# Another order of the stages of a spectral tokenizer, attention and FFN layer, with block 2's tables held back by one wait

**Trace summary.** How to read it: one execution, slowest core, us unless ns; L and a number is a source line. 1 busy time by engine, 2 the same in 40 slices (tenths; PEclk the granted TensorE clock), 3 DMA queues, 4 the chain that set the end, 5 groups by cost and what they waited for, 6 DMA issues and landing times.

```text
span 594.5 us, 12482 instructions; the slowest of 8 cores (585.4 to 594.5 us)
## 1 busy us (share of the span) xinstructions
PE 473.1 (80%) x4788; PEld 357.1 (60%) x4788; DVE 337.6 (57%) x847; ACT 294.3 (50%) x820; POOL 232.0 (39%) x310
## 2 busy tenths in 40 slices
PE   0435555563277889998888998999999999999996
PEld 0334434452266777977567976578876777666663
DVE  1701625243178323573458788797755766478765
ACT  1112526153156423484344785556763666656763
POOL 2202424233131071014424147852155464456664
PEclk9995757555599879999897999999999999999999
DMA  8999999999679887489711002100000000000100
GB/s 234 323 339 333 327 337 329 337 309 334 210 232 338 279 276 268 160 296 301 247 40 36 2 19 54 55 1 2 2 2 0 36 2 1 7 32 0 37 2 36
DMA packets 23547, 91.78 MB, mean 154 GB/s; under 512 B 3840, under 2 KB 10368, under 8 KB 15168
## 3 DMA queue, kind: packets, MB, share of 16 engines
q1 hardware_dynamic: 16432, 74.73, 37.9%
q0 software_dynamic: 4240, 13.90, 7.0%
q10 hardware_dynamic: 2816, 2.36, 1.4%
HBM read 86.78 MB, written 4.19 MB: 153 GB/s over the span
## 4 chain that ended last, share of the span: by engine, by line
PE 54%; DMA 23%; DVE 8%; issue 7%; ACT 4%; POOL 2%; SPq 1%; DVEq 0%; ACTq 0%
DMA table<-in_table 23%; PE bank L524 14%; PE bank L718 9%; PE bank L234 9%; PE bank L732 7%; PE bank L625 2%; PE bank L658 2%; PE bank L557 2%; DVE acc_u L1238 2%; PE bank L670 1%; POOL acc_u L1336 1%; PE bank L668 1%; PE bank L547 1%; PE bank L678 1%; ACT acc_u L941 1%
## 5 line engine op out<-in xcount | busy, mean ns | idle before, releaser
L234 PE MATMUL bank<-table,x_scaled 128*32 128x128 f32 x2048 | 94.9, 341 | 65.1 <-DMA table<-in_table 40.6
L234 PEld LDWEIGHTS bank<-table,x_scaled 128*32 128x32 f32 x2048 | 73.8, 136 | 81.3 <-issue 80.4
L1347 POOL DMA_DIRECT2D w_raw<-in_w_all x49 | 27.5, 562 | 164.2 <-DVE w_below L1025 101.7
L718 PE MATMUL bank<-yt_hi,w_ternary 128*128 128x256 f16 x264 | 61.2, 277 | 0.8 <-DVE acc_g L1238 0.4
L718 PE MATMUL bank<-yt_lo,w_ternary 128*128 128x256 f16 x264 | 61.1, 277 | 0.0
L1336 POOL TENSOR_TENSOR acc_g<-acc_g 128x256 f32<-128x256 f32 x44 | 37.2, 845 | 55.8 <-DVE acc_g L1238 55.4
L242 ACT ACTIVATE z_stage<-bank 128x512 f32<-128x512 f32 x32 | 19.0, 594 | 75.3 <-PE bank L234 75.2
L1238 DVE SCALAR_TENSOR_TENSOR acc_g<-bank,w_scale,acc_g 128x256 f32<-128x256 f32 x88 | 38.5, 479 | 31.1 <-ACT acc_g L941 31.1
L524 PE MATMUL bank<-xt_hi,wa_hi 128*128 128x256 f16 x192 | 52.7, 274 | 0.8 <-issue 0.8
L524 PE MATMUL bank<-xt_hi,wa_lo 128*128 128x256 f16 x192 | 52.6, 274 | 0.0
L524 PE MATMUL bank<-xt_lo,wa_hi 128*128 128x256 f16 x192 | 52.6, 274 | 0.0
(11 more groups left out here) (210 smaller groups left out, 1161.5 us busy)
## 6 DMA issues: line engine op xcount, KB each, us to landing
table<-in_table SPq DMA_DIRECT2D x64, 1024.0 KB, 9.1
w_raw<-in_w_all POOLq DMA_DIRECT2D x53, 256.0 KB, 8.1
x_in<-in_x SPq DMA_DIRECT2D x1, 2056.0 KB, 12.1
out<-h SPq DMA_DIRECT2D x8, 256.0 KB, 2.1
z<-z_stage SPq DMA_DIRECT2D x112, 16.0 KB
z_tok<-z ACTq DMA_DIRECT2D x6, 256.0 KB, 2.9
dft_sb<-in_dft SPq DMA_DIRECT2D x1, 512.0 KB, 21.8
w_tok<-z ACTq DMA_DIRECT2D x2, 256.0 KB, 18.6
```

Source lines behind the costliest of these rows:

```text
L234: mm = self.nc.tensor.matmul(out, flat[:, j, m * R:m * R + GROUP], table[:, i, j, :], start=(j == 0 and m > 0), stop=(j == J - 1), tile_po ...
L718: mm = nc.tensor.matmul(bank(job, r)[:, sl(at * T, T)], wt[:, n, sl(c * P, P)], y[:, c, :], start=not last, stop=last)
L1347: pool.dma_start(raw_of(kind, i), w_all[A_PIECES + i if kind == "m" else i]).then_inc(raw_loaded[n % RAW_RING], 16)
```

**Starting point.**

| | before |
|---|---|
| time, median of 3 runs | 594.35 us (593.93 to 597.0) |
| profiled execution: its own time, span of its slowest core | 596.47 us, 594.5 us |
| spans of the eight cores | 585.4 to 594.5 us |
| PE, DVE, ACT, POOL busy | 473.1, 337.6, 294.3, 232.0 us |
| mean rate of the core's DMA over the span | 154 GB/s (91.78 MB) |
| chain that ended last | PE 54%, DMA 23%, DVE 8%, issue 7% |

**Computes.**

```python
# tokenizer: Legendre sum over l for every order m, then a Fourier sum over m
coeff = jax.lax.complex(xi[..., 0], xi[..., 1]) * sqrt_eig.astype(jnp.complex64)
x = jnp.einsum('nlm,mlk->nkm', coeff, pct.astype(jnp.complex64))   # pct: 257 x 256 x 256 f32
u = jnp.fft.irfft(x, n=NLON, axis=-1, norm='forward')
...
h = h + _L0_attn_ref(_layernorm(h, axis=-1), ...)   # q, k, v with a causal conv, delta rule over 256 positions, gate, o
h = h + _L0_ffn_ref(_layernorm(h, axis=-1), ...)    # silu(x Wg') * (x Wu') Wd', weights rounded to -1, 0, 1 by groups of 128
```

**Change tried.**

`ORDER` holds the same stages in another sequence. Around the start of unit 0, eight instead of four `a` pieces stand ahead of `z.0`; `dft0.0` and `dft1.0` stand one `a` apart with no `L` between them, and `z.1` comes after `k1.0`. Later, `z.3` and `dft0.3` stand earlier and `yt.1` later. In SyncE's program the load of step 32's table, the first of block 2, now waits until both transfers of `z.0` have landed; as the queue is in order, all later loads stand behind that wait.

```diff
--- before.py
+++ after.py
@@ -57,19 +57,19 @@
 
 
 ORDER = """
-m m L L setup L L L L L m L m L L L m L m m L m L L m L L m L m L m L L m m m L L m L L L m m a L L L m m a m L L a L a z.0 a a a
-a dft0.0 a L a dft1.0 a L z.1 nx.0 a a L L xt.0 m k0.0 ba.0 a L k1.0 bb.0 q0.0 a q1.0 L decay.0 L sk.0 L v0.0 sq.0 v1.0 sv.0 L
-ss.0 kk.0 L L a L vt.0 norm.0 qk.0 L gq.0 L gk.0 t0.0 gate1.0 ct1.0 cr.0 lb.0 L tct1.0 ct2.0 dft0.1 tct2.0 L a dft1.1 nx.1 a
-gate0.0 L ct3.0 tct3.0 xt.1 ct4.0 L tct4.0 k0.1 k1.1 ct5.0 ba.1 a q0.1 bb.1 tct5.0 L q1.1 L sk.1 v0.1 L ct6.0 decay.1 a sq.1 cr.1
-L tct6.0 v1.1 oa.0 w1.0 w0.0 L o.0 L og.0 ss.1 L kk.1 L qk.1 ot.0 norm.1 L lb.1 gk.1 L h0.0 m L L gq.1 t0.1 h1.0 sv.1 ln.0 L vt.1
-L gate0.1 ct1.1 ny.0 z.2 gate1.1 tct1.1 yt.0 ct2.1 m m tct2.1 dft0.2 dft1.2 ct3.1 tct3.1 F nx.2 ct4.1 m tct4.1 xt.2 F ct5.1 ba.2
-k0.2 k1.2 tct5.1 sk.2 bb.2 q0.2 q1.2 ct6.1 decay.2 tct6.1 v0.2 F v1.2 w1.1 w0.1 m o.1 sq.2 kk.2 qk.2 oa.1 ss.2 sv.2 og.1 m norm.2
-gk.2 gq.2 m gate0.2 m gate1.2 F ot.1 m lb.2 vt.2 r.2 h0.1 m h1.1 d d z.3 t0.2 d ct1.2 F tct1.2 ln.1 dft0.3 dft1.3 ct2.2 F tct2.2
-nx.3 F ct3.2 d F tct3.2 xt.3 m d ct4.2 m k0.3 tct4.2 ba.3 bb.3 d k1.3 q0.3 decay.3 q1.3 sk.3 v0.3 ct5.2 d tct5.2 F ct6.2 v1.3 sq.3
-tct6.2 d m F w1.2 w0.2 F sv.3 oa.2 o.2 qk.3 ny.1 ss.3 kk.3 og.2 yt.1 norm.3 lb.3 d gate1.3 gq.3 gk.3 ot.2 gate0.3 F h1.2 F h0.2 d
-t0.3 F d ct1.3 vt.3 ln.2 tct1.3 F d ct2.3 F d ny.2 d tct2.3 F d ct3.3 F tct3.3 F ct4.3 d F tct4.3 d F d ct5.3 F yt.2 r.3 d tct5.3
-F d ct6.3 d tct6.3 F w1.3 w0.3 F o.3 oa.3 d og.3 F d d ot.3 F F d h0.3 F h1.3 ln.3 d F d F d ny.3 F d F yt.3 d d F F d d F d F F d
-F d F d d F d F F d F d E d d d
+L m L L setup m L m L L L m L L m m m L m L L m m L L L m m m L L L L m L m m L L L L m L L m L a L L m m a m L a a L a L a a a
+z.0 a dft0.0 a dft1.0 nx.0 L m a L xt.0 a L k0.0 ba.0 L k1.0 L a z.1 sk.0 bb.0 q0.0 q1.0 a L decay.0 sq.0 L v0.0 L v1.0 L ss.0 L a
+sv.0 kk.0 L a vt.0 norm.0 gk.0 qk.0 L gate1.0 t0.0 gq.0 L ct1.0 L tct1.0 lb.0 a dft0.1 ct2.0 L a tct2.0 a dft1.1 ct3.0 L nx.1 L
+cr.0 gate0.0 tct3.0 xt.1 ct4.0 L k0.1 tct4.0 ba.1 L k1.1 ct5.0 bb.1 q0.1 tct5.0 L q1.1 sk.1 sq.1 L L v0.1 ct6.0 L decay.1 tct6.0
+cr.1 v1.1 w0.0 w1.0 L a oa.0 o.0 L ss.1 og.0 L qk.1 kk.1 ot.0 norm.1 gq.1 L lb.1 gk.1 m L sv.1 h0.0 L L t0.1 h1.0 ln.0 m L vt.1
+ct1.1 L ny.0 gate0.1 tct1.1 yt.0 ct2.1 z.2 m gate1.1 tct2.1 m dft0.2 dft1.2 ct3.1 tct3.1 F nx.2 ct4.1 tct4.1 xt.2 F ct5.1 ba.2
+k0.2 k1.2 sk.2 tct5.1 bb.2 q0.2 q1.2 ct6.1 decay.2 tct6.1 v0.2 F v1.2 w0.1 w1.1 m o.1 kk.2 sq.2 oa.1 qk.2 sv.2 og.1 ss.2 m d
+norm.2 z.3 gq.2 gk.2 gate0.2 F m lb.2 dft0.3 d ot.1 m vt.2 r.2 h0.1 d t0.2 m h1.1 ct1.2 F tct1.2 ln.1 dft1.3 gate1.2 ct2.2 F
+tct2.2 nx.3 F d ct3.2 xt.3 F tct3.2 d m ba.3 k0.3 bb.3 ct4.2 m k1.3 tct4.2 q0.3 q1.3 d decay.3 v0.3 ct5.2 sk.3 d tct5.2 F sq.3
+ny.1 ct6.2 v1.3 tct6.2 d m F w0.2 w1.2 m ss.3 sv.3 F o.2 oa.2 kk.3 lb.3 qk.3 norm.3 d gate1.3 gk.3 og.2 gq.3 ot.2 yt.1 gate0.3 F
+h0.2 d t0.3 F d F h1.2 ct1.3 F vt.3 tct1.3 d ct2.3 F ln.2 d tct2.3 F d ny.2 ct3.3 d F tct3.3 d F d F ct4.3 d F tct4.3 F yt.2 ct5.3
+d r.3 tct5.3 F d ct6.3 F d tct6.3 d w1.3 w0.3 F o.3 oa.3 og.3 F d d ot.3 F h0.3 F d F h1.3 d ln.3 F ny.3 d F d F d F yt.3 d d F F
+d d F d F d F d F F d d F F d F d d F d E d d
 """
 
 
@@ -494,6 +494,8 @@
 
         pair = 0
         for s in range(L_STEPS):
+            if s == H_STEPS:
+                sp.wait_ge(z_loaded[0], 32)
             lg.load(sp, s)
             if s == T_RING - 1:
                 for dst, src in const_srcs:
```

**Effect.** The kernel now needs 2.5% less time.

The kernel takes 580.12 us, median of four runs (577.74 to 582.36), against 594.57 us of the kernel before in the same comparison: a ratio of 0.9749, 95% interval 0.9701 to 0.9797, or 14.45 us less. The profiled execution took 582.36 us, its slowest core spans 580.6 us. Where before and after read alike, the code line is two higher after, as SyncE's program got two lines.

A forecast was written before the change was run, and what follows sets the result against it. DMA was taken to bound the kernel until about 150 us and PE from 350 us, with a 14.74 us hole between. 7.5 - 3.5 + 2 = 6 us gained gave 588.3 us, range 579 to 597.

The forecast's parts named there:

- 3.5 of charges: Losses set against the shorter hole: 1.5 us for table 32, 1 us for extra a pieces, 1 us for later tables.
- the rest of the new order: Order changes other than the hole and its charges: plus 2 us gained, uncertain, as PE is full there.
- The hole: PE idle from 144.7 to 159.44 us: clearing tables 32 to 34 cuts 14.7 to about 7 us, gaining 7.5 us.
- Copy and stores: In PE's idle time before unit 0's Fourier sum: expected to fall from about 11 to 4 us.
- the load back from z: z.0's load, just before unit 0's first Fourier sum: expected to take 3 us.
- The charges: Table 32 starting only after z.0 lands, 1.5 us; later tables and block 2's empty ring, 1 us.
- the other side: Block 2 misses three tables, 9.6 us, paced by tables until 290 us: about 597.5 us; slower by over 0.5% 0.16.
- The 1 us charged for four more weight pieces: Four a pieces ahead of z.0 add 1 MB to the DMA-bound stretch, mostly offset at the hole's end; 1 us lost.
- What is gained at 160 us should largely reach the end: From unit 0's Fourier sum on: the gain largely lasts since PE is full later; 6 us in all.

**Why the prediction was right in direction and too small.**

The prediction was 588.3 us, a gain of 6 us: 7.5 from a shorter hole, less 3.5 of charges, and 2 for the rest of the new order. The hole is the time in which TensorE (PE) stands still at 145 us, between the last Legendre step of block 1 and the first Fourier sum of unit 0, while the results are copied, stored to z and loaded back. Measured were 580.12 us against 594.57, a gain of 14.45.

**The main cause** is the order of the stages between 200 and 320 us, while block 2's Legendre steps are woven into units 0 and 1. With the new order up to 320 us and the old one behind, the kernel took 580.4 us; with the new order only up to 200 us, 592.8 us, both with the wait in SyncE's program. By medians of the eight cores, from 200 to 320 us PE waited 6.5 us for tables and 3.7 us for the triangular solve's matrix in the second of these, 2.6 and 0.2 us in the first. In the kernel before it is 6.3 and 3.7 us, in the kernel after 3.0 and 0.4. Summed from the clock records, PE also spent part of those 120 us at the lower of its two clock levels: 9.4 us in the kernel before, 5.9 in the kernel after and 2.9 with the new order up to 320 us and the old one behind (means of the eight cores, which differ widely: 6.8 to 17.1, 0 to 10.2 and 0 to 6.2).

**The step that failed** was the term for the rest of the new order, put at "plus 2 us gained, uncertain, as PE is full there". The order alone, without the wait in SyncE's program, took 582.3 us against 595.5, a gain of 13.2. PE is busy 50.00 of 50 us from 450 to 500 us, but only 106 to 108 of the 120 us from 200 to 320 in the kernel before: the windows it rests on are from 100 to 150 and from 450 to 500 us, and the stretch between was priced as if it were like the second. The sum looked only at the one large gap of 14.7 us, while seven waits of at most 2.6 us stood behind it on one core (7.4 us for tables, 3.2 for the solve).

**The hole** was sized right for the old order, but not for the kernel after, and its worth was wrong. "From 14.7 to about 7 us" is near what the wait does in the old order: by medians of the eight cores the stretch from the last step of block 1 to the Fourier sum fell from 15.3 to 8.7 us. As nothing but the wait differs there, and it holds back the three tables that used to be issued in the hole, holding them back does shorten it. But with the wait alone the kernel took 596.1 us against 595.5, no gain at all. In the kernel after the hole is 11.4 us, so 4 us went instead of 7.5. Copy and stores fit there, with some 5 us for the 4 expected; the load back from z was the term that was mis-sized, with 6.75 us for 3, where such loads took 2.7 to 3.1 on the slowest core before.

**The charges** of 2.5 us, for tables that start late and with an empty ring, were too small by 5 in the old order. With the wait alone the first transposes behind the Fourier sums came at 172.8 us instead of 172.1, so the 7 us won were given back by waits before the first Legendre steps of block 2, whose tables start only when the load has landed. That is the mechanism of the other side in the prediction (the tables that used to fly in the hole are missed), and it took the gain of the hole but no more. The time given for that side, 597.5 us, is 1 us more than its own terms make (594.35 - 7.5 + 9.6 = 596.45). The 1 us charged for four more weight pieces ahead of the load was too small as well, if they are the cause: the new order's start makes the hole longer, from 15.3 to 17.4 us without the wait and from 8.7 to 11.4 with it. In the kernel after, four loads of weight pieces are issued between 149.0 and 152.8 us, around the load that takes 6.75 us, and in the kernel before none is issued from 148.6 to 158.4. No run moved them alone, so this cause is read from the rows and not shown.

**"What is gained at 160 us should largely reach the end"** held for gains made later: with the new order up to 240 us, up to 280 and up to 320 the kernel took 588.2, 586.7 and 580.4 us, and the stretch from 320 us to the end stayed at 268.1 to 268.4 us in all kernels with the old order there, whatever came before. It did not hold for the hole. In the old order the lead was gone by 173 us, as tables, not PE, set the pace. In the new order, whose two Fourier sums of unit 0 stand together, the wait brings the transposes 6 us earlier (165.7 against 171.8), and 1.5 us of that is left in the median span, or 2.2 us in the times, whose intervals overlap; whether the wait is worth anything there stays open.

**Not foreseen** was that parts of one order don't add up. With all else as in the kernel of 580.4 us, the new places of the Legendre steps between 200 and 320 us with the old sequence of the other stages took 593.5 us, the new sequence of the others with the old places of the steps 594.4. Likewise the new order up to 200 us was worth 0.6% (with the wait), that from 200 to 320 us alone 0.9% (without it), both 2.5%: alone, the second made PE wait 4.28 us for sums of squares. The rows put this down to the old start, which delivers them late; no run tested it alone.

**What to carry to other kernels.**

Before a change of order is costed by its one visible gap, list what PE waits for in each stretch of 20 us, also where its share looks high: seven waits of at most 2.6 us, and the lower clock behind them, were worth more here than one of 14.7. In this kernel the steps that free a ring's buffer did best when they stood so that the DMA was asked for data at a more even rate, and they seem to be at the same time the filler for waits of dependent chains; so move both together, and test an order as a whole, as halves of it may show nothing. Holding loads back for a small urgent transfer gave nothing here where what waits for the held loads came next.

**What the runs showed of the hardware.**

PE's clock in the records has two levels here, 1.00 and half of it. In the kernel with the stretch from 200 to 320 us alone, an idle time of 4.28 us was followed by ten microseconds with a granted 0.76, although PE was busy 10.00 of 10 us in them, and then by ten with 1.00. The 32 matmuls of a Legendre step take 1.08 us at the full level and 1.94 at the lower one. By the Trainium skill, "TensorE: Matmul & The Clock Gate", Part 1: The HAM clock gate, the throttled clock of 1.2 GHz is the resting state and activity releases it to 2.4; the rows agree.

The same part of that page of the Trainium skill states that a third core of a die with dense matmuls brings the clock to 1.95 GHz. Here all eight cores run them, and the measurement decides otherwise: from 450 to 500 us PE is busy 50.00 of 50 us at a granted 1.00, and its 256-column matmuls start 0.11 us apart, with a median of 0.109 us on each of the eight cores. At one column in each cycle, which is an estimate, that is about 2.35 GHz, and 1.95 GHz would put them 0.131 us apart:

```profile
480.50 0.27 PE L720 MATMUL bank<-yt_hi,w_ternary 128*128 128x256 f16 x1
480.61 0.27 PE L720 MATMUL bank<-yt_lo,w_ternary 128*128 128x256 f16 x1
480.72 0.27 PE L720 MATMUL bank<-yt_hi,w_ternary 128*128 128x256 f16 x1
```

Small urgent transfers pay for bulk loads on another queue: the copy, the last stores (four of 16 KB) and two loads of 256 KB each took 15.3 us, from the last Legendre step to the Fourier sum by the median of the eight cores, with three 1 MB tables issued ahead, and 8.7 us, in the same order, with these held back.
